# Pairwise dot products of 32 features: larger loads in a shorter ring, and another split of the last units

## The diff under test

- A load has four units (32 KB a partition) and the ring three places: 12 units instead of 8. The first and the last load are each issued in four parts of one unit, with a semaphore for each part.
- TensorE's loop has 12 units a turn, after the four units of the first load.
- The eight stores of a group are issued together, behind one load in four, in the order 0, 4, 1, 5, 2, 6, 3, 7 of the windows.
- Of the last eight units, four are packed as a small group with eight stores of their own, and four are stored whole. ScalarE issues those four stores, after it has copied its half and waited for VectorE's.

```diff
-UNITS_PER_LOAD = 2
+UNITS_PER_LOAD = 4
-LOAD_RING = 4
+LOAD_RING = 3
-TURNS = UNITS // RING
+TURNS = (UNITS - UNITS_PER_LOAD) // RING
-WHOLE_UNITS = 8
+LAST_UNITS = 4
+WHOLE_UNITS = 4
+ORDER = [0, 4, 1, 5, 2, 6, 3, 7]
...
+            for u in range(UNITS_PER_LOAD):
+                pe.wait_ge(first_loaded[u], 16)
+                dots(RING - UNITS_PER_LOAD + u, u)
             with pe.Fori(0, TURNS) as turn:
                 for b in range(RING):
+                    part, unit = divmod(b, UNITS_PER_LOAD)
                     if unit == 0:
+                        pe.wait_ge(x_loaded[part], turn * 16 + 16)
+                    elif part == LOAD_RING - 1:
+                        pe.wait_ge(later_loaded[unit - 1], turn * 16 + 16)
+                    dots(b, turn * RING + UNITS_PER_LOAD + b)
...
+            eng.wait_ge(stored[1], (GROUP_TURNS + 1) * FOURS * 16)
+            for n in range(LAST_UNITS):
+                eng.wait_ge(dots_ready, LAST_START + n + 1)
+                copy_unit(copy, own, n % SLOTS, lambda rows: in_group(1, LAST_TILES, rows, n), True)
             for n in range(WHOLE_UNITS):
                 eng.wait_ge(dots_ready, UNITS - WHOLE_UNITS + n + 1)
                 copy_unit(copy, own, n % SLOTS, lambda rows: whole[rows, n, :, :], False)
+                if store_whole:
+                    store_whole(n)
...
+            def store_whole(n):
+                wait_copied(act, UNITS - WHOLE_UNITS + n + 1)
+                act.dma_start(whole_out[n], whole[:, n, :, :]).then_inc(whole_stored[n], 16)
...
+            def load_parts(n, loaded):
+                for u in range(UNITS_PER_LOAD):
+                    sp.dma_start(x[:, RING - UNITS_PER_LOAD + u, :],
+                                 x_t[n, :, u * UNIT_COLS:(u + 1) * UNIT_COLS]).then_inc(loaded[u], 16)
...
+            load_parts(0, first_loaded)
+            for n in range(1, LOAD_RING):
+                load(n - 1, n)
+            for n in range(LOAD_RING, LOADS):
+                wait_free(n)
+                if n < LOADS - 1:
+                    load((n - 1) % LOAD_RING, n)
                 else:
+                    load_parts(n, [x_loaded[LOAD_RING - 1]] + later_loaded)
+                group, other = divmod(n, LOADS_PER_GROUP)
+                if other == 0:
+                    wait_copied(sp, FIRST_UNITS + (group - 1) * UNITS_PER_GROUP)
+                    for q in ORDER:
+                        if group == 1:
+                            store(0, FIRST_TILES, 1, q)
+                        else:
+                            store(FIRST_TILES + (group - 2) * TILES_PER_GROUP, TILES_PER_GROUP, group % PACKS, q)
+            wait_copied(sp, LAST_START)
+            for q in ORDER:
+                store((LAST_START - UNITS_PER_GROUP) * TILES_PER_UNIT, TILES_PER_GROUP, 0, q)
+            wait_copied(sp, LAST_START + LAST_UNITS)
+            for q in ORDER:
+                store(LAST_START * TILES_PER_UNIT, LAST_TILES, 1, q)
```

More of the change, by code:

```diff
@@ L43 @@
 FIRST_UNITS = 8
-WHOLE_UNITS = 8
+LAST_UNITS = 4
+WHOLE_UNITS = 4
 PACKS = 2
+LAST_START = UNITS - WHOLE_UNITS - LAST_UNITS
 GROUP_TURN = PACKS * UNITS_PER_GROUP
-GROUP_TURNS = (UNITS - FIRST_UNITS - UNITS_PER_GROUP - WHOLE_UNITS) // GROUP_TURN
+GROUP_TURNS = (UNITS - FIRST_UNITS - UNITS_PER_GROUP - LAST_UNITS - WHOLE_UNITS) // GROUP_TURN
 TILES_PER_GROUP = UNITS_PER_GROUP * TILES_PER_UNIT
 FIRST_TILES = FIRST_UNITS * TILES_PER_UNIT
+LAST_TILES = LAST_UNITS * TILES_PER_UNIT
 WHOLE_TILES = WHOLE_UNITS * TILES_PER_UNIT
@@ L54 @@
 LOADS_PER_GROUP = UNITS_PER_GROUP // UNITS_PER_LOAD
-STORES_PER_LOAD = 2
+ORDER = [0, 4, 1, 5, 2, 6, 3, 7]
 def pairwise_dots_kernel(nc: bass.Bass, x_t: bass.AP, out: bass.AP, whole_out: bass.AP):
@@ L69, in pairwise_dots_kernel @@
         gram = ctx.enter_context(nc.psum_tensor("gram", [PARTITIONS, SLOTS, UNIT_DOTS], fp32))
+        first_loaded = [sem(f"first_loaded{u}") for u in range(UNITS_PER_LOAD)]
         x_loaded = [sem(f"x_loaded{b}") for b in range(LOAD_RING)]
-        second_loaded = {b: sem(f"second_loaded{b}") for b in (0, LOAD_RING - 1)}
+        later_loaded = [sem(f"later_loaded{u}") for u in range(1, UNITS_PER_LOAD)]
         dots_ready = sem("dots_ready")
@@ L85, in _, with dots @@
         def _(pe):
+            def dots(b, units):
+                for n in range(COPIERS):
+                    pe.wait_ge(copied[n], units + 1)
+                for t in range(TILES_PER_UNIT):
+                    for half in range(TILE_COLS // PAIR_COLS):
+                        cols = slice(t * TILE_COLS + half * PAIR_COLS, t * TILE_COLS + (half + 1) * PAIR_COLS)
+                        own = gram[half * PAIR_COLS:(half + 1) * PAIR_COLS, b % SLOTS, t * PAIR_COLS:(t + 1) * PAIR_COLS]
+                        last = nc.tensor.matmul(
+                            own, x[:, b, cols], x[:, b, cols], start=True, stop=True)
+                last.then_inc(dots_ready, 1)
+            for u in range(UNITS_PER_LOAD):
+                pe.wait_ge(first_loaded[u], 16)
+                dots(RING - UNITS_PER_LOAD + u, u)
             with pe.Fori(0, TURNS) as turn:
                 for b in range(RING):
-                    load, unit = divmod(b, UNITS_PER_LOAD)
+                    part, unit = divmod(b, UNITS_PER_LOAD)
                     if unit == 0:
[L90 to L102, removed]
+                        pe.wait_ge(x_loaded[part], turn * 16 + 16)
+                    elif part == LOAD_RING - 1:
+                        pe.wait_ge(later_loaded[unit - 1], turn * 16 + 16)
+                    dots(b, turn * RING + UNITS_PER_LOAD + b)
         def in_group(buffer, tiles, rows, n):
@@ L123, in copy_group, with copy_all @@
                 copy_unit(copy, own, n % SLOTS, lambda rows: in_group(buffer, TILES_PER_GROUP, rows, n), True)
-        def copy_all(eng, copy, own):
+        def copy_all(eng, copy, own, store_whole=None):
             eng.sem_inc(copied[own], SLOTS)
@@ L140, in copy_all @@
             eng.wait_ge(stored[0], GROUP_TURNS * FOURS * 16)
-            copy_group(eng, copy, own, UNITS - WHOLE_UNITS - UNITS_PER_GROUP, 0)
+            copy_group(eng, copy, own, LAST_START - UNITS_PER_GROUP, 0)
+            eng.wait_ge(stored[1], (GROUP_TURNS + 1) * FOURS * 16)
+            for n in range(LAST_UNITS):
+                eng.wait_ge(dots_ready, LAST_START + n + 1)
+                copy_unit(copy, own, n % SLOTS, lambda rows: in_group(1, LAST_TILES, rows, n), True)
             for n in range(WHOLE_UNITS):
@@ L144, in copy_all, with wait_copied @@
                 copy_unit(copy, own, n % SLOTS, lambda rows: whole[rows, n, :, :], False)
+                if store_whole:
+                    store_whole(n)
+        def wait_copied(eng, units):
+            for n in range(COPIERS):
+                eng.wait_ge(copied[n], units + SLOTS)
         @block.vector
@@ L151, in _, with place, load @@
         def _(act):
[L152 to L157, removed]
+            def store_whole(n):
+                wait_copied(act, UNITS - WHOLE_UNITS + n + 1)
+                act.dma_start(whole_out[n], whole[:, n, :, :]).then_inc(whole_stored[n], 16)
+            copy_all(act, nc.scalar.copy, 1, store_whole)
         @block.sync
         def _(sp):
[L161 to L169, removed]
+            def place(part):
+                return x[:, part * UNITS_PER_LOAD:(part + 1) * UNITS_PER_LOAD, :].rearrange("p u c -> p (u c)")
+            def load(part, n):
+                sp.dma_start(place(part), x_t[n]).then_inc(x_loaded[part], 16)
+                if part == LOAD_RING - 1:
+                    for u in range(1, UNITS_PER_LOAD):
+                        sp.sem_inc(later_loaded[u - 1], 16)
+            def load_parts(n, loaded):
+                for u in range(UNITS_PER_LOAD):
+                    sp.dma_start(x[:, RING - UNITS_PER_LOAD + u, :],
+                                 x_t[n, :, u * UNIT_COLS:(u + 1) * UNIT_COLS]).then_inc(loaded[u], 16)
             def store(first, tiles, buffer, q):
@@ L175, in store, with wait_free @@
                 sp.dma_start(to.rearrange("(p c) -> p c", p=ROWS), windows).then_inc(stored[buffer], 16)
-            def load_free(n, b, in_parts=False):
+            def wait_free(n):
                 sp.wait_ge(dots_ready, (n - LOAD_RING + 1) * UNITS_PER_LOAD)
-                if in_parts:
-                    load_parts(b % LOAD_RING, n)
-                else:
[L183 to L218, removed]
+            load_parts(0, first_loaded)
[5 more added lines that the diff above has]
+                    load((n - 1) % LOAD_RING, n)
+                else:
+                    load_parts(n, [x_loaded[LOAD_RING - 1]] + later_loaded)
[7 more added lines that the diff above has]
+                            store(FIRST_TILES + (group - 2) * TILES_PER_GROUP, TILES_PER_GROUP, group % PACKS, q)
@@ L219, in _ @@
+            wait_copied(sp, LAST_START)
[4 more added lines that the diff above has]
+                store(LAST_START * TILES_PER_UNIT, LAST_TILES, 1, q)
```

(3 more changed lines are left out.)

## The computation

```python
dot = jnp.einsum('bnd,bmd->bnm', x, x)      # x: (16384, 32, 128) float32
iu, ju = jnp.triu_indices(32, k=1)
flat = dot[:, iu, ju]                       # (16384, 496)
```

## Where the time went without the edit

| | before |
|---|---|
| time, median of 3 runs (lowest to highest) | 725.22 us (725.09 to 726.55) |
| profiled execution, its own time | 724.85 us |
| its span in the trace | 723.1 us |
| TensorE matmul busy | 539.4 us (75%) |
| VectorE, ScalarE busy | 480.8 us (66%), 403.8 us (56%) |
| share of the 16 DMA engines that the queue's packets took | 99.6% |
| moved | 305.22 MB, mean 422 GB/s |
| chain that ended last | DMA of `x` 77%, TensorE 20% |

### One profiled run, no edit

One profiled execution on the slowest core, in us unless ns is written; L12 is line 12 of the kernel. 1 busy time (PEld: TensorE's weight loads), 2 busy tenths in 40 slices (PEclk: granted clock), 3 DMA queues, 4 the chain that ended last, 5 costly groups with the idle time before them and its releaser, 6 DMA issues.

```text
span 723.1 us, 36728 instructions
## 1 busy us (share of the span) xinstructions
PE 539.4 (75%) x16384; PEld 525.9 (73%) x16384; DVE 480.8 (66%) x1008; ACT 403.8 (56%) x1009; POOL 0.2 (0%) x4
## 2 busy tenths in 40 slices
PE   5777877787687777867868678677777777777774
PEld 5777877777687776867858678677677776677774
DVE  3776766668667676775757758576675766856654
ACT  3565655556556565564646547465564655655543
POOL 0000000000000000000000000000000000000000
PEclk9999999989999999998999999999999999999998
DMA  9999999999999999999999999999999999999996
GB/s 371 429 413 431 428 429 429 429 428 430 429 428 428 431 429 431 428 428 430 429 430 429 429 430 430 428 431 427 430 430 428 429 431 427 429 430 428 431 425 228
DMA packets 23980, 305.22 MB, mean 422 GB/s; under 512 B 4256, under 2 KB 4256, under 8 KB 5344
## 3 DMA queue, kind: packets, MB, share of 16 engines
q1 hardware_dynamic: 23968, 305.09, 99.6%
HBM read 268.44 MB, written 36.63 MB: 422 GB/s over the span
## 4 chain that ended last, share of the span: by engine, by line
DMA 77%; PE 20%; issue 2%; DVE 1%; SPq 1%; DVEq 0%
DMA x<-x_t 77%; PE gram L100 20%; SPq L162 0%; DVE packed L115 0%; DVE packed L117 0%; DVEq L62 0%; DVE whole L115 0%; SPq L169 0%; SPq L168 0%
## 5 line engine op out<-in xcount | busy, mean ns | idle before, releaser
L100 PE MATMUL gram<-x 128*64 128x64 f32 x16384 | 539.4, 230 | 175.2 <-DMA x<-x_t 128.9
L100 PEld LDWEIGHTS gram<-x 128*64 128x64 f32 x16384 | 525.9, 146 | 188.6 <-DVE packed L117 162.2
L115 DVE COPY packed<-gram 32x512 f32<-32x512 f32 x496 | 337.9, 681 | 227.9 <-PE gram L100 220.8
L115 ACT COPY packed<-gram 32x512 f32<-32x512 f32 x496 | 286.6, 578 | 302.1 <-PE gram L100 299.2
L117 DVE COPY packed<-gram 32x192 f32<-32x192 f32 x496 | 167.4, 338 | 0.0
L117 ACT COPY packed<-gram 32x192 f32<-32x192 f32 x496 | 151.9, 306 | 0.0
L115 DVE COPY whole<-gram 32x512 f32<-32x512 f32 x16 | 10.9, 681 | 7.4 <-PE gram L100 7.2
L115 ACT COPY whole<-gram 32x512 f32<-32x512 f32 x16 | 9.2, 578 | 9.1 <-PE gram L100 9.0
L115 ACT ACT_TABLE_LOAD x1 | 1.3, 1283 | 0.8 <-PEq L230 0.8
L230 POOL MEMSET const-bfloat16-1.0<- 128x1 bf16 x1 | 0.1, 102 | 0.0
L230 POOL MEMSET const-uint8-127<- 128x1 uint8 x1 | 0.1, 102 | 0.0
## 6 DMA issues: line engine op xcount, KB each, us to landing
x<-x_t SPq DMA_DIRECT2D x126, 2048.0 KB, 17.6
dots<-packed SPq DMA_DIRECT2D x60, 304.0 KB, 14.1
dots<-packed SPq DMA_DIRECT2D x60, 240.0 KB, 17.2
x<-x_t SPq DMA_DIRECT2D x4, 1024.0 KB, 10.3
whole_dots<-whole SPq DMA_DIRECT2D x8, 256.0 KB, 6.1
dots<-packed SPq DMA_DIRECT2D x4, 152.0 KB, 15.0
dots<-packed SPq DMA_DIRECT2D x4, 120.0 KB, 16.5
```

The source lines that it names most:

```text
L100: last = nc.tensor.matmul(own, x[:, b, cols], x[:, b, cols], start=True, stop=True)
L115: done = copy(to[:, 0:FOURS, :, :], dots)
```

## A guess before measuring

The 16 DMA engines were taken as the bound: 305.22 MB at 431 GB/s are 708 of the 723.1 us span. From 725.2 us, 2 for cheaper packets and a further 0.2 came off, giving 723.0 us, range 719.0 to 726.6.

## On the chip

Change in run time: +0.66%.

The changed kernel took 730.16 us (median of 4 runs, 729.83 to 731.69) against 725.15 us before on the same chip: a ratio of 1.0066 (95% interval 1.0053 to 1.0079), slower by some 5 us. The profiled execution took 731.69 us, the longest of the four, with a span of 729.9 us; that of before took 724.85 us, the shortest of its four.

The account below looks back on a forecast made before the run.

Parts of the forecast that it names:

- The step that failed: In the middle, only the cost of moving a byte can change, as 126 loads of 16 KB become 62 of 32 KB.
- The sum: Whole kernel: 725.2 - 2 - 0.2, so 723.0 us.
- Its route to slower: Behind the last load, 3.8 MB of stores run at 300 GB/s rather than 431, giving 728 us; slower has chance 0.15.
- Fewer, larger packets: In the middle, about 480 fewer packets an engine at 11 ns each: at most 5.3 us gained, 2 us taken.
- The depth of loads in flight: In the ring, about as deep as before: three of four units are as much ahead of TensorE as four of two.
- The end: After the last units' load, TensorE's later finish cancels the smaller store backlog and 0.5 MB fewer stored bytes: change about 0.

## Review

### Why the prediction was wrong

It forecast 723.0 us and a gain as more likely than not; the kernel became slower, 730.2 us against 725.2. A unit below is 64 samples, 8 KB a partition, and the kernel has 256. The usual time of a packet is the median for its size.

- **The main cause** is that the eight stores of a group of 16 units were issued together, where before there were two behind each of four loads. With only that done to the kernel before, the time went from 725.4 to 735.0 us; with only that undone by half in the changed kernel (four stores behind each of two loads), it went from 730.2 to 721.8 us. The 16 DMA engines of the changed kernel stood idle for only 1.0 us each between their first packets and their last, so the cost is in the packets: they took 18.6 us an engine beyond the usual times of their sizes, 6.0 before and 6.9 with the stores in two halves. With only the bunch added to the kernel before, it was 15.3 us, 9.3 more, and the time rose by 9.7 us. Of the changed kernel's store packets 78% started with 12 or more store packets in flight at once, 0% before and 2% in halves.
- **The step that failed**: for all of the span but its end, the forecast took the stores to cost the same wherever they stand in the queue. It said that in the middle only the cost of moving a byte could change, and then priced the load packets alone; the stores issued eight at a time, a part of the change, were given no term. The sum lacked +12.6 us (18.6 - 6.0). Its route to slower looked for slow stores only behind the last load, not at the 15 bunches ahead of it.
- **Fewer, larger packets gain**: the forecast bounded this at 5.3 us from 11 ns a packet, and took 2. Measured, two 16 KB packets take 2 x 611 = 1222 ns and one of 32 KB 1213, so 9 ns; the usual times of all load packets fall from 1008 x 0.611 + 32 x 0.309 = 625.8 to 496 x 1.213 + 64 x 0.309 = 621.4 us an engine, 4.4 us. The bound was good, and the gain is more than double what was taken from it. The Trainium skill, "DMA: Bandwidth & Descriptors", section "Why small descriptors are slow (HBM only)", gives each packet a fixed overhead; the 9 ns agree that there is one, even at 16 KB.
- **The depth of loads in flight** stays sufficient, as forecast: the engines' idle time of 1.0 us each leaves no more to be lost to it. By the packet records the loads of four units land one by one, 9.7 to 16.0 us apart, and not in pairs. TensorE waits longer for them (166.7 us, 128.9 before), but with the stores in two halves it still waits 160.0 us in a kernel that is faster than before, so these waits do not account for the loss.
- **The end** was forecast to be neutral: eight units of TensorE work after the load that completes at 702.1, the last copy done at 718.9 and the span's end 4.3 us later. Measured, it was twelve units from 699.5 us: only then did units 244 to 247 begin, which came in one load, where before units 246 and 247 had begun at 690.4. That delay stems from the middle. From the last copy to the end it was 4.0 us, near the forecast, but partly by luck: of the 0.73 MB still to move, 0.35 MB were stores of the small last group, which the forecast did not count there.
- **Where the sum stands now**: -5.7 us of usual packet times (fewer load packets, fewer stored bytes and the smaller last stores together) and +12.6 us of longer packets are +6.9 us, and the two profiled spans differ by 729.9 - 723.1 = 6.8 us. That the two agree so closely is partly chance, as idle time is not in the sum, and the two medians differ by 5.0 us only: the profiled runs were the longest of the changed kernel and the shortest of before.
- **What spreading the stores fully would not have mended**: with two stores behind each of four large loads the packets were as quick as before (6.0 us beyond usual), but the kernel took 728.1 us, since the last stores of a group then stand in the queue behind eight more units of loads than before, and VectorE's copies waited 191.7 us for their buffer. Four and four keeps both: few stores at once, and the buffer free in time.
- **Left open**: why store packets, and loads just ahead of them, take longer around a bunch. That 12 and more store packets are in flight at once goes with it in every kernel traced, but whether this number or the eight in a row on each engine is what counts was not separated. The order in which a group's eight windows are stored moved the bunched kernel with large loads by about 4 us (734 us in the order 0 to 7, 730.2 in the order 0, 4, 1, 5 and so on), but not the one with small loads (735.0 and 735.9), so it is not settled whether which partitions are read at once is part of it. Bunches of four with loads of two units were not tried.

### What to carry to other kernels

Where the DMA engines bound a kernel, count what happens at once as well as bytes and packets: here small stores did best dealt out among the loads, two or four at a time, which also left only some of the 16 engines writing while the others read (that this is the reason is not shown). Before loads are made larger, look at what is tied to their count; here the stores were placed by loads, so a load of twice the size either bunched them or delayed the release of their buffer. A DMA share of 1.00 does not say that packets run at their usual speed (it stood beside 391 GB/s around a bunch and 437 GB/s just ahead); compare the rate of slices with and without stores.

### What the hardware showed that was not expected

- All 16 engines came to the stores at almost the same time: at the middle of 727 of the 1920 full-size store packets of the changed kernel, 16 store packets were in flight, and a bunch cost each engine some 0.8 us more (12.6 us over the 15 bunches behind loads). In the kernel before, 5.9 store packets were in flight on average when one started before 690 us, and these took 0.4 us an engine beyond their usual times, against 5.8 us in the changed kernel. The Trainium skill, "DMA: Bandwidth & Descriptors", section "Queues, rings and completion order", says that on each engine descriptors are consumed in ring order. The trace agrees as far as it goes: the 128 packets of eight stores issued together, eight for each engine, are done within 7.5 to 9.3 us for a whole group, with 13 of them in flight on average.
- The slow packets are not only stores: of the 12.6 us, loads have 7.9 and stores 4.7. In the changed kernel 377 of 7722 load packets of 32 KB that started before 690 us took over 10% longer than usual (52 of 15881 of 16 KB before), 226 of them in the 4 us ahead of a bunch: the window of 316 to 320 us, in which loads still prevail, is already down to 391 GB/s.
